# Logit and position products ahead of a transposition in TensorE's order of a pipelined stage

## The edit

In TensorE's list of a tick, the logit product (lag 4) and the position product (lag 5) stand right behind the squares, ahead of the transposition of the mixed rows (`turned`) and the first projection. Before, they stood behind those two. No product is added or taken away, the lists of the other engines are as they were, and no wait is changed.

```diff
-            ticks(pe, [(4, routed), (1, transposed), (2, squares), (3, turned), (1, projected(0)),
-                       (4, logit), (5, position), (3, output), (1, queries), (1, projected(1)),
+            ticks(pe, [(4, routed), (1, transposed), (2, squares), (4, logit), (5, position),
+                       (3, turned), (1, projected(0)), (3, output), (1, queries), (1, projected(1)),
                        (0, last_norm), (2, mix)], last_norm_end)
```

## The computation

```python
def proj(W, bb): z = x + x @ W.T + bb          # then split into 16 heads of 16
q, k1, k2, v1, v2 = ...
S1 = einsum('bhnd,bhne->bhde', k1, v1) / n;  S2 = einsum('bhnd,bhne->bhde', k2, v2) / n
out = q@S1*v2m*g1 + (S1*S2).sum(2)*g2 + q@S2*v1m*g3 + q@(S1*S2)*g4
out = layernorm(out) * ln_g + ln_b
x = x + out @ Wo.T + bo
...
logits = layernorm(x) @ router_weight.T + router_bias
topk_logits, topk_idx = top_k(logits, 4)
```

## Baseline

| what | value |
|---|---|
| time, median of 3 runs | 1263.65 us (1261.68 to 1263.81) |
| the profiled execution's own time | 1260.47 us |
| its span | 1258.7 us |
| TensorE (PE) busy | 1181.2 us, 94% |
| VectorE (DVE) busy | 922.1 us, 73% |
| ScalarE (ACT) busy | 832.1 us, 66% |
| GpSimd (POOL) busy | 376.9 us, 30% |
| granted TensorE clock, mean | 0.978 of full speed |

### One profiled run, no edit

How to read it: one execution, slowest core, us unless ns; L and a number is a source line. 1 busy time by engine, 2 the same in 40 slices (tenths; PEclk the granted TensorE clock), 3 DMA queues, 4 the chain that set the end, 5 groups by cost and what they waited for, 6 DMA issues and landing times. The chain is left out here.

```text
span 1258.7 us, 24405 instructions
## 1 busy us (share of the span) xinstructions
PE 1181.2 (94%) x7917; PEld 1065.2 (85%) x7917; DVE 922.1 (73%) x1652; ACT 832.1 (66%) x1465; POOL 376.9 (30%) x413
## 2 busy tenths in 40 slices
PE   7999999999999999999878999975999999999995
PEld 6989999999999999999767777863889889889885
DVE  1477787777777877777656777764888888888883
ACT  1367787877787788877645454532677777777764
POOL 2000000000000000000011454465186676676675
PEclk9999999999999999999999999976999999999998
DMA  4497999899989985655310111113565576566563
GB/s 171 150 301 227 243 250 245 246 250 244 246 246 247 245 230 175 199 183 175 96 51 1 36 50 42 42 64 109 177 161 162 137 173 158 146 169 168 147 146 36
DMA packets 103989, 205.77 MB, mean 163 GB/s; under 512 B 18665, under 2 KB 45553, under 8 KB 103922
## 3 DMA queue, kind: packets, MB, share of 16 engines
q1 hardware_dynamic: 81010, 166.78, 43.3%
q0 software_dynamic: 22912, 38.17, 15.9%
HBM read 164.93 MB, written 42.12 MB: 164 GB/s over the span
## 5 line engine op out<-in xcount | busy, mean ns | idle before, releaser
L493 DVE TENSOR_TENSOR n_lo<-n_raw,n_hi 112x1024 fp32r<-112x1024 f32 x128 | 156.3, 1221 | 14.9 <-ACT n_hi L368 14.7
L631 PE MATMUL ps_m<-v_hi,w_hi 128*128 128x256 f32 x512 | 150.1, 293 | 4.5 <-DVE w_lo L498 4.5
L498 DVE TENSOR_TENSOR w_lo<-ps_v,w_hi 128x512 fp32r<-128x512 f32 x128 | 87.7, 685 | 89.1 <-ACT w_hi L380 89.1
L1472 POOL DMA_DIRECT2D r_xs<-a_bias_row x40 | 24.5, 612 | 413.0 <-PE ps_s L598 413.0
L631 PE MATMUL ps_m<-v_hi,w_lo 128*128 128x256 f32 x512 | 144.8, 283 | 0.0
L631 PE MATMUL ps_m<-v_lo,w_hi 128*128 128x256 f32 x512 | 144.7, 283 | 0.0
L598 PE MATMUL ps_s<-halves,g_hi 128*128 128x404 f32 x512 | 141.5, 357 | 0.2 <-DVE halves L488 0.2
L1815 POOL DMA_INDIRECT out<-e_y,e_token x64 | 112.7, 1761 | 84.0 <-ACT e_y L1869 66.0
L368 ACT ACTIVATE n_hi<-n_raw 112x1024 fp32r<-112x1024 f32 x128 | 135.1, 1055 | 1.1 <-DMA n_raw<-ctxN 1.1
L488 DVE TENSOR_TENSOR halves<-stage,halves 128x1616 fp32r<-128x1616 f32 x64 | 117.8, 1841 | 14.9 <-ACT halves L361 14.9
L1890 ACT ACTIVATE stage<-e_ps_u,e_gub 128x512 f32<-128x512 f32 (+1 forms) x96 | 59.3, 618 | 102.9 <-PE e_ps_u L2031 58.2
(11 more groups left out here) (282 smaller groups left out, 3360.4 us busy)
## 6 DMA issues: line engine op xcount, KB each, us to landing
stage<-ctxT SPq DMA_DIRECT2D x64, 808.0 KB, 6.7
n_raw<-ctxN SPq DMA_DIRECT2D x64, 448.0 KB, 5.8
n_raw<-ctxN SPq DMA_DIRECT2D x64, 384.0 KB, 7.0
e_gu_raw<-gu SPq DMA_DIRECT2D x48, 512.0 KB, 5.1
r_xs<-a_bias_row POOLq DMA_DIRECT2D x40, 514.0 KB, 4.6
e_dn_raw<-dn SPq DMA_DIRECT2D x24, 512.0 KB, 4.5
e_x_raw<-r_xs SPq DMA_DIRECT2D x16, 514.0 KB, 4.8
rows<-ws_w SPq DMA_DIRECT2D x4, 1024.0 KB, 7.3
```

The source lines that it names most:

```text
L493: dve.tensor_tensor(n_lo[b][:, :, :], n_raw[c % 2][:, :, b, :], n_hi[b][:, :, :].bitcast(F32), ALU.subtract).then_inc(n_lo_done, 1)
L498: dve.tensor_tensor(w_lo[c % 2][:, :, :, b, :].rearrange("p h k q -> p k h q"), ps_v[b][:, :].rearrange("p (k h q) -> p k h q", k=CT, h=2) ...
L631: mm = pe.matmul(ps_m[:, 0:D], x[:, h, k, :, :], y[:, ft, :], start=c == 0 and h == 0 and k == 0 and i == 0, stop=c == CH - 1 and h == 1 a ...
```

## Forecast, written ahead of the run

The prediction took TensorE's queue and a ScalarE-VectorE loop as almost level, with the loop deciding. Later transpositions (0 to 3 us) less a few tenths made about +0.6 us on 1263.65: 1264.2 us, range 1259.5 to 1267.5.

## Measured

The kernel needs nearly the same time, 0.23% more.

The changed kernel took 1265.54 us (median of 8 runs, 1263.96 to 1267.31) against 1263.41 us (8 runs, 1261.15 to 1263.81) of the kernel before: ratio 1.0023, 95% interval [1.0013, 1.0033]. The change cost about 0.2%. Timed twice more it gave 1.0013 [0.9993, 1.0033] and 1.0016 [1.0001, 1.0031].

A forecast was written before the change was run, and what follows sets the result against it.

The forecast's parts named there:

- a loop through ScalarE and VectorE: In ticks of about 11.5 us, said to run almost level with TensorE's queue, entering TensorE only at the transposition and following projection.
- The wait would be filled: Before the mixed rows' transposition: logit and position products (0.79 us) fill TensorE's idle time, its path some 0.6 us shorter per tick.
- The gain would not reach the end: At ScalarE's copy of the routed rows, which starts with no wait marked: transpositions that arrive sooner gain nothing there.
- The transposition would start 0 to 0.2 us later: In some 14 full ticks: TensorE free at about 763.3 to 763.5 against a transposition at 763.28, 0 to 3 us more.
- A few tenths would come back in the last ticks: In the nearly empty last ticks: the output product no longer stands behind the logits, giving back a few tenths of a us.
- The sum, +0.6 us: Whole kernel: the later transpositions less the tenths from the last ticks, about +0.6 us on 1263.65.

## Looking back

### Why the prediction was right

It forecast 1264.2 us, 0.6 us more, in a range of 1259.5 to 1267.5; 1265.5 us were measured, 2.1 us more by the medians (ratio 1.0023). It was right in its mechanism: the saved TensorE time does not reach the end, because a loop through ScalarE and VectorE sets the ticks. This is the main cause of the measured outcome, no gain: a pair of looped ticks took 23.02 us before and 23.05 to 23.07 us after, though TensorE's wait was filled. What made most of the 2 us it did not foresee, and that the time fell near the forecast is in part luck.

- *The wait would be filled, some 0.6 us of TensorE's path per tick.* Right: the wait for the normalized rows went from 12.5 us to 0.2 us.
- *The gain would not reach the end, since a loop through ScalarE and VectorE sets the ticks.* Right, and shown twice. With the products moved into the loop, between the transposition and the projection, a tick without a clock dip (a stretch at the lower granted clock) grew by 0.86 us, about the price of the products, 0.79 us. With two dense products added to TensorE's queue in every tick, outside the loop, a pair of looped ticks stayed at 23.02 us, with TensorE recorded busy for 22.97 of them. Of the 1.5 us that TensorE waited for the normalized rows in a pair before, 1.0 us stands after at the head of the ticks, as a wait for the next rows.
- *The transposition would start 0 to 0.2 us later in each of 14 full ticks, 0 to 3 us in all.* The mechanism was right, the size at its low end. The transposition follows the end of the normalized rows by 768.14 - 767.98 = 0.16 us instead of 763.28 - 763.22 = 0.06 us: the products start 0.15 us after VectorE's read of the bank, near the 0.2 us assumed, and TensorE is through with them 0.94 us later, not 0.79. But a looped pair grew by 0.03 to 0.05 us, and the five pairs of the loop took 0.2 us more in the trace without a dip there. Ahead of the loop one tick was 0.36 us shorter (11.26 instead of 11.62 us). From the second to the last normalization that trace took 160.0 us, three traces before 159.7 to 160.5 us: nothing is left of the 0 to 3 us.
- *A few tenths would come back in the last ticks.* Right: from the last normalization to the last list address, the one trace after that ran there wholly at the lower clock took 12.4 us, the three before 12.8 us.
- *The sum, +0.6 us.* It lies below the middle of its own terms (1.5 us, less a few tenths), and no reason was given for that. In the traces the stretch in which the change acts, from the second normalization to the last list address, took 173.0 us before and 173.3 us after; without the dips of two of the three traces after (0.9 us of the mean) it would be some 0.7 us shorter than before, an estimate. So the 2 us more are not the forecast delay in a larger size.
- *Not in the sum: the granted clock.* The 2 us go together with it. Over 90 executions a straight line of time against mean clock takes up 2.3 of the 2.5 us between the mean times of the two kernels; at equal clock the new order costs 0.26 us (+-0.68), which cannot be told from zero. A dip in a looped tick cost about 1.4 us (13.37 us against the 11.97 us of the same tick in a trace without one), and two of three traces after have one, none of three before. With the products between transposition and projection, which cost 20 us, dips made about 9 of the 21 us by which the stage grew in its trace, also an estimate.

What stays open is where the 2 us come from. The mean clock is no clean cause: it also falls when TensorE waits longer at the lower level, as in a second trace of the kernel before (2.1 us more of waiting for the last scattered rows, 0.977 instead of 0.978). The traces put 4.2 us of their 5.2 us ahead of the first product that moved, where the order cannot act, and the kernel before measured against itself came out at 0.9983 [0.9969, 0.9998]. On the other side, the mean clocks of three series after (0.9739 to 0.9749) all lie below those of three series before (0.9765 to 0.9783). So how much of the lower clock the new order brings, and how much comes with each loading of a kernel, is not settled. With the products between transposition and projection the same products in another order had a lower clock in every run (0.960 to 0.969), but TensorE's waits were also longer there; that the order tested here lowers the clock by 0.0024 is only likely. The two dense products behind the mix did not keep the clock up: their trace still had a dip.

### What to carry to other kernels

Before filling an engine's wait, ask which loop the wait belongs to: if the work behind it is released by other engines, the filled time turns up as a wait elsewhere, here at the head of the same tick. Test it cheaply by adding useless work to the engine, no more than the wait is long (here 0.46 us a tick): if the ticks stay the same, the engine does not set them. And time the old kernel against itself before believing a difference of 0.2%: here it differed from itself by 0.17%. A record of the granted clock beside each time tells how much of a difference goes with the clock, though not which of the two moved first.

### What the runs showed of the hardware that was not expected

TensorE's granted clock fell to its lower level in the midst of a stage, where TensorE is recorded busy for most of the time. In the third trace of the changed kernel it was busy for 2.00 of 2.00 us from 786 to 788 us at the full clock, with squares from 64 rows each, and for 1.89 of the next 2.00 us, with the products of 8 columns and a transposition; in these the clock fell (0.92 on the mean), and from 790 us it was 0.50. The Trainium skill, "TensorE: Matmul & The Clock Gate", Part 1 (The HAM clock gate), says that there are two levels and that activity releases the lower one; the recorded 0.50 and 1.00 agree. Its sections on oscillation and on a second failure mode put falls down to TensorE standing idle, in long waits or in many short ones; here only 0.33 us of idle time (a wait for `xf` that ended at 785.75 us) stands between 784 and 788 us, so the measurement goes further than these sections: the clock also fell with TensorE recorded as busy.

The same page of the Trainium skill, in Part 1, says that one kernel has a different number of matmuls at the lower clock from run to run. The runs agree in that the clock differs: 23 executions of the kernel before on one chip had mean clocks from 0.973 to 0.981, and times from 1258.74 to 1267.07 us.

The read that waits for the last scatters of the middle stage started 2.7 us or about 5 us after the last of them was handed out (861.63 to 864.34 us, and 861.65 to 866.68 us), in two traces of one and the same kernel.
